# Kernel with a serial scan: a last turn with its own places for chunks 28 to 30, pairwise additions for chunk 31's sums, chunk 1's in-projection earlier

### What is the reference?

```python
x = x + layernorm(attn(layernorm(x)))          # x: 8 x 512 x 128, float32
x = x + layernorm(ffn(layernorm(x)))
# attn: x_proj = silu(x @ W_in.T); k, v, beta, q and router logits from x_proj; then a scan over 512 steps:
def step(S, inp):                              # S: 8 x 4 x 32 x 32
    # uw: softmax of the logits, the two largest kept and normalized; kn: k normalized
    retrieved = einsum('bnij,bnj->bni', S, kn)
    outer = (v - retrieved)[..., :, None] * kn[..., None, :]
    S_new = (1 - uw) * S + uw * tanh(beta[..., None] * S + outer)
    Sq = einsum('bnij,bj->bni', S_new, q_t)
    out_t = einsum('bn,bnd->bd', softmax, Sq * Sq * sigmoid(Sq))   # y = out @ W_out.T
# ffn: h = silu(w1 x) * w2 x; h = gelu(h1 h); h = gelu(h2 h); w3 h   (hidden width 512)
```

### What was edited?

In turn 31 each engine now follows a list of its own (`pe_between_last` and its three counterparts). The work of chunks 28, 29 and 30 stands at other places in it: the sums of chunk 30 at p 0 to 4, hidden layers of chunk 28 at p 5 to 10, gates and ups of chunk 29 at p 8 and 11, the out-projection of chunk 30 at p 11 and 12, the down-projection of chunk 28 at p 13, the first hidden layer of chunk 29 at p 13 to 15. The 15 multiplications with the identity that summed part of chunk 31's first half in turn 31, the 15 for its second half after it, and one large reduction on VectorE are replaced by six VectorE additions (1024, 1024, 1024, 512, 256 and 128 elements for each partition) after the scan. The lists behind turn 31 are reordered. At the start, the in-projection of chunk 1 moves from turn -1 to turn -2 (in a PSUM bank of its own), its tanh and silu to earlier places of turn -1, and chunk 0's v and beta travel in two separate transfers each way.

```diff
+                if k == -1:
+
+                    store_v_first()
+                    load_q(0)
+                    store_kn(0)
+                    store_beta_first()
+                    store_r(0)
+                    load_kn(0)
+                    load_v_first()
+                    load_beta_first()
                 if real(k + 1):
-                    load_q(k + 1)
-                    store_vb(k + 1)
-                    store_kn(k + 1)
-                    if k < 0:
-                        store_r(k + 1)
-                        load_kn(k + 1)
-                        load_vb(k + 1)
-                    else:
+                    if k >= 0:
+                        load_q(k + 1)
+                        store_vb(k + 1)
+                        store_kn(k + 1)
...
             a, b, c, d = LAST
+            residual(c)
             state_q(T - 1)
-            up_product(0, b)
-            up_product(1, b)
-            inv_sqrt(NORM_Y, c)
+            inv_sqrt(NORM_X1, c)
             inv_sqrt(NORM_O, a)
-            residual(c)
-            inv_sqrt(NORM_X1, c)
             result(a)
+            up_product(0, c)
+            up_product(1, c)
             inv_sqrt(NORM_Y, d)
+            inv_sqrt(NORM_O, b)
             residual(d)
             inv_sqrt(NORM_X1, d)
-            up_product(0, c)
-            up_product(1, c)
-            inv_sqrt(NORM_O, b)
+            result(b)
...
             squash(1, T)
-            copy_up(b)
-            sq_tanh_of(d)
-            y_norm_last(c)
-            o_norm_last(a)
             gelu1_last(b)
             x1_norm_last(c)
-            y_norm_last(d)
             copy_x1nT_last(c)
+            sq_tanh_last()
             gelu2_last(b)
-            x1_norm_last(d)
+            o_norm_last(a)
             gate(c)
             copy_up(c)
+            y_norm_last(d)
+            o_norm_last(b)
+            x1_norm_last(d)
             copy_x1nT_last(d)
+            gelu1_last(c)
             gate(d)
             copy_up(d)
-            o_norm_last(b)
-            gelu1_last(c)
             gelu1_last(d)
...
-            def sum_rest():
-
-                dve.wait_ge(q_used, T + SR)
-                nc.vector.tensor_reduce(sq_rest[:, :], Pq[:, (NC - 1) % 2, PE_SUMS:].rearrange("p j t i -> p (t i) j"),
-                                        AX.X, ALU.add).then_inc(sq_rest_ready, 1)
+            def sum_level(i, first, n, count):
+
+                par = (NC - 1) % 2
+                if i == 0:
+                    dve.wait_ge(q_used, T + SR)
+                    lo, hi = (Pq[:, par, j:j + n].rearrange("p j t i -> p (j t i)") for j in (first, first + N // 2))
+                else:
+                    dve.wait_ge(sq_t_ready, count)
+                    lo, hi = (sq_t[:, j:j + n].rearrange("p j x -> p (j x)") for j in (0, n))
+                nc.vector.tensor_tensor(sq_t[:, first:first + n].rearrange("p j x -> p (j x)"), lo, hi, ALU.add
+                                        ).then_inc(sq_t_ready, 1)
...
+            GATE_LAST_AT = (((1, 0), (1, 1), (2, 0), (2, 1), (2, 2), (3, 0), (3, 1), (3, 2)),
+                            ((9, 2), (10, 0), (10, 1), (11, 0), (11, 1), (11, 2), (12, 0), (12, 1)))
+
+            def dve_between_last(p, slot):
+                a, b, c, _ = LAST
+                at = (p, slot)
...
+                for q in range(2):
+                    if at in GATE_LAST_AT[q]:
+                        gate_product(*divmod(GATE_LAST_AT[q].index(at), 2), a + q)
...
+                if p == 13 and slot < 2:
+                    norm_stats(NORM_Y, slot, psY, y_psum, c + 1)
+                if at == (13, 2):
+                    norm_aggr(NORM_Y, c)
+                if at == (14, 2):
+                    norm_shift(NORM_Y, c)
+                if p == 14 and slot < 2:
+                    norm_stats(NORM_O, slot, tile_of(DOWN_BANK[a], 0), o_psum, a + 1)
+                if at == (15, 0):
+                    norm_aggr(NORM_O, a)
...
             blend(1, T - 1)
-            gate_products(0, b)
-            gate_products(1, b)
-            sum_rest()
-            norm_row(NORM_Y, tile_of(Y_BANK[c], 0), y_psum, c + 1, c)
-            norm_row(NORM_O, tile_of(DOWN_BANK[a], 0), o_psum, a + 1, a)
-            norm_shift(NORM_Y, c)
+            norm_row(NORM_X1, x1[:, c % X1R], x1_ready, c + 1, c)
+            sum_level(0, 0, N // 4, 0)
+            sum_level(0, N // 4, N // 4, 0)
+            sum_level(1, 0, N // 4, 2)
+            norm_shift(NORM_X1, c)
+            sum_level(2, 0, N // 8, 3)
+            sum_level(3, 0, N // 16, 4)
+            sum_level(4, 0, 1, 5)
             readout(0, 0, d)
             readout(0, 1, d)
+            norm_shift(NORM_O, a)
             readout_own(0)
             readout_own(1)
-            norm_shift(NORM_O, a)
-            norm_row(NORM_X1, x1[:, c % X1R], x1_ready, c + 1, c)
-            norm_shift(NORM_X1, c)
+            gate_products(0, c)
+            gate_products(1, c)
             norm_row(NORM_Y, tile_of(Y_BANK[d], 0), y_psum, d + 1, d)
+            norm_row(NORM_O, tile_of(DOWN_BANK[b], 0), o_psum, b + 1, b)
             norm_shift(NORM_Y, d)
             norm_row(NORM_X1, x1[:, d % X1R], x1_ready, d + 1, d)
+            norm_shift(NORM_O, b)
             norm_shift(NORM_X1, d)
-            gate_products(0, c)
-            gate_products(1, c)
-            norm_row(NORM_O, tile_of(DOWN_BANK[b], 0), o_psum, b + 1, b)
-            norm_shift(NORM_O, b)
             gate_products(0, d)
...
+            SUM_Q_LAST_AT = {0: (0, 6), 1: (6, 13), 2: (13, 20), 3: (20, 27), 4: (27, 32)}
+            H1_LAST_AT = {5: (0, 7), 6: (7, 14), 7: (14, 16)}
+            H2_LAST_AT = {8: (0, 3), 9: (3, 10), 10: (10, 16)}
+            PROJECT_LAST_AT = {11: (0, 3), 12: (3, 8)}
...
+            def pe_between_last(p):
+                a, b, c, d = LAST
+                if p in SUM_Q_LAST_AT:
+                    sum_q(c, *SUM_Q_LAST_AT[p])
+                if p in H1_LAST_AT:
+                    hidden1(a, *H1_LAST_AT[p])
+                if p == 7:
+                    down(a - 1, d)
+                    transpose_x1n(b, d)
+                if p == 8:
+                    gates_ahead(b)
+                if p in H2_LAST_AT:
+                    hidden2(a, *H2_LAST_AT[p])
+                if p == 11:
+                    ups(b, d)
+                if p in PROJECT_LAST_AT:
+                    project(c, d, *PROJECT_LAST_AT[p])
+                if p == 13:
+                    down_last(a)
+                    hidden1_ahead(b, 0, 3)
+                if p == 14:
+                    hidden1_ahead(b, 3, 8)
+                if p == 15:
+                    hidden1_ahead(b, 8, 16)
...
+                if k == -2 and p == 8:
+                    transpose_xn(1)
+                if k == -2 and p == 10:
+                    project_in(1)
...
-            down_last(a)
-            sum_q_last(1, 0, PE_SUMS)
-            hidden1_last(b, 0, half)
-            add_sum_rest()
-            hidden1_last(b, half, whole)
-            project_last(d)
-            hidden2_last(b, 0, half)
+            hidden2_last(b, 0, whole)
             transpose_x1n_last(c)
-            hidden2_last(b, half, whole)
             gates_last(c)
             ups_last(c)
+            project_last(d)
+            down_last(b)
+            hidden1_last(c, 0, whole)
             transpose_x1n_last(d)
-            down_last(b)
             gates_last(d)
             ups_last(d)
-            hidden1_last(c, 0, whole)
+            hidden2_last(c, 0, half)
             hidden1_last(d, 0, whole)
-            hidden2_last(c, 0, whole)
+            hidden2_last(c, half, whole)
             hidden2_last(d, 0, whole)
             down_last(c)
             down_last(d)
```

More of the change, by code:

```diff
@@ L139, in sandwich @@
         r_own = sb("r_own", P, B, CH)
-        sq_rest = sb("sq_rest", P, CH * NI)
+        sq_t = sb("sq_t", P, N // 2, CH * NI)
+        sq_a_end = sb("sq_a_end", P, CH * NI)
+        sq_b_end = sb("sq_b_end", P, CH * NI)
         o_st = sb("o_st", P, D)
@@ L244, in sandwich @@
         vb_stored = sem("vb_stored")
+        v_first_stored = sem("v_first_stored")
+        v_first_in = sem("v_first_in")
         r_stored = sem("r_stored")
@@ L341, in store_vb, with store_v_first, store_beta_first, load_v_first @@
                                vb_st[:, :, :].rearrange("p k (b t) -> p (k b) t", b=B)).then_inc(vb_stored, 16)
+            def store_v_first():
+                sync.wait_ge(v_staged, 1)
+                sync.dma_start(vb_d[0, 0].rearrange("b p t -> p b t"), vb_st[:, 0].rearrange("p (b t) -> p b t", b=B)
+                               ).then_inc(v_first_stored, 16)
+            def store_beta_first():
+                sync.wait_ge(beta_staged, 1)
+                sync.dma_start(vb_d[0, 1].rearrange("b p t -> p b t"), vb_st[:, 1].rearrange("p (b t) -> p b t", b=B)
+                               ).then_inc(vb_stored, 16)
+            def load_v_first():
```

(191 more changed lines are left out.)

79 lines of the change are left out of this document (41 added, 38 removed).

### What did one profiled run look like?

The page is one execution under the profiler, slowest core; times in us unless marked ns, Lnnn a source line. Parts: engine busy times, 40 slices in busy tenths (PEclk is TensorE's granted clock), DMA queues, the critical chain, the costliest instruction groups (busy, mean ns, idle before and its releaser), DMA issues.

```text
span 1254.1 us, 28736 instructions
## 1 busy us (share of the span) xinstructions
PE 966.8 (77%) x7152; PEld 847.5 (68%) x7152; DVE 1207.6 (96%) x6187; ACT 859.7 (69%) x2792; POOL 1002.2 (80%) x2107
## 2 busy tenths in 40 slices
PE   5778777777777777777777777777777777777798
PEld 4667666666666666666666666666666666666688
DVE  5999999999999999999999999999999999999992
ACT  4676677777777777777777777777777777776652
POOL 3789888888888888888888888888888888888763
PEclk9999999999999999999999999999999999999999
DMA  2411111111111101111101111101111110111000
GB/s 66 154 34 31 33 35 27 25 25 36 34 37 36 23 19 37 34 36 36 25 21 33 35 34 37 34 22 22 36 33 37 36 23 18 34 32 34 6 6 10
DMA packets 161974, 41.48 MB, mean 33 GB/s; under 512 B 134160, under 2 KB 151824, under 8 KB 161808
## 3 DMA queue, kind: packets, MB, share of 16 engines
q1 hardware_dynamic: 161536, 39.61, 14.3%
q10 hardware_dynamic: 272, 0.03, 0.0%
HBM read 28.46 MB, written 9.11 MB: 30 GB/s over the span
## 4 chain that ended last, share of the span: by engine, by line
DVE 88%; issue 8%; PE 2%; POOL 0%; ACT 0%; DMA 0%; SPq 0%; ACTq 0%; POOLq 0%
DVE Pk L917 20%; DVE S L948 19%; DVE delta L923 17%; DVE PS L931 10%; DVE PS L939 8%; DVE cst L1007 3%; DVE gate_t L1024 2%; DVE shift L1015 1%; DVE bo L968 1%; DVE cmv L1011 1%; DVE PS L961 1%; DVE xpT L1034 1%; DVE ss L1043 1%; PE PS L1573 1%; DVE usum_e L1123 1%
## 5 line engine op out<-in xcount | busy, mean ns | idle before, releaser
L478 POOL TENSOR_TENSOR bS<-S,vb_ring 128x96 f32<-128x96 f32 x1022 | 414.9, 406 | 194.6 <-DVE S L948 192.1
L640 ACT ACTIVATE G<-S,r_ring 128x96 f32<-128x96 f32 (+1 forms) x1024 | 406.3, 397 | 75.1 <-DVE S L948 14.8
L645 ACT ACTIVATE PS<-PS 128x96 f32<-128x96 f32 (+1 forms) x1024 | 267.8, 262 | 269.7 <-DVE PS L939 133.8
L1321 PE MATMUL PS<-bS,ident 128*128 128x96 f32 x1024 | 236.3, 312 | 238.7 <-DVE PS L931 235.3
L469 POOL TENSOR_TENSOR Pq<-S,q_ring 128x256 f32<-128x256 f32 x512 | 376.8, 736 | 0.7 <-DVE S L948 0.7
L1321 PEld LDWEIGHTS PS<-bS,ident 128*128 128x128 f32 x1024 | 152.5, 188 | 332.5 <-DVE PS L931 330.7
L948 DVE SCALAR_TENSOR_TENSOR S<-PS,r_ring,G 128x96 f32<-128x96 f32 (+1 forms) x1024 | 352.1, 344 | 1.6 <-ACT PS L645 1.6
L931 DVE TENSOR_TENSOR PS<-delta,PS 128x96 f32<-128x96 f32 (+1 forms) x1024 | 296.7, 290 | 1.2
L1332 PE MATMUL PS<-Pq,ident 128*128 128x128 f32 x1984 | 270.2, 279 | 30.6 <-POOL Pq L469 30.6
L917 DVE TENSOR_TENSOR Pk<-S,PS 128x96 f32<-128x96 f32 (+1 forms) x1024 | 289.6, 283 | 2.8 <-POOL Pk L459 0.7
L923 DVE TENSOR_REDUCE delta<-Pk 128x3 f32<-128x99 f32 (+1 forms) x1024 | 290.8, 284 | 1.4
(11 more groups left out here) (134 smaller groups left out, 1204.0 us busy)
## 6 DMA issues: line engine op xcount, KB each, us to landing
q_ring<-q_scratch SPq DMA_DIRECT2D x32, 256.0 KB
kn_ring<-kn_scratch SPq DMA_DIRECT2D x32, 256.0 KB, 2.9
vb_scratch<-vb_st SPq DMA_DIRECT2D x32, 128.0 KB, 4.7
vb_ring<-vb_scratch SPq DMA_DIRECT2D x32, 128.0 KB, 2.1
bo_own<-bo SPq DMA_DIRECT2D x248, 8.0 KB, 1.9
x_in<-x_dram SPq DMA_DIRECT2D x32, 64.0 KB
kn_scratch<-kn_st SPq DMA_DIRECT2D x126, 16.0 KB
out_dram<-o_st SPq DMA_DIRECT2D x31, 64.0 KB
```

Source lines behind the costliest of these rows:

```text
L478: nc.gpsimd.tensor_tensor(bS[:, HALF[h]], S[:, (g - 1) % SR, HALF[h]], vb_ring[:, c % 2, 1, HALF[h], s].unsqueeze(2).to_broadcast([P, ROWS ...
L640: nc.scalar.activation(G[:, HALF[h]], S[:, (g - 1) % SR, HALF[h]], ACT.Copy, scale=r_ring[:, c % 2, 1, s:s + 1]).then_inc(G_ready[h], 1)
L645: nc.scalar.activation(U[h], pre[h], ACT.Tanh).then_inc(U_ready[h], 1)
L1321: nc.tensor.matmul(PS[:, A, 0:ROWS[0] * N], ident[:, :], bS[:, HALF[0]].rearrange("p i j -> p (i j)"), start=False, stop=True, skip_group_ ...
```

### How fast was the old version?

| | |
|---|---|
| median of 3 runs | 1254.62 us (1254.51 to 1255.62) |
| profiled execution, its own time | 1255.98 us |
| its span in the trace | 1254.1 us |
| mean granted TensorE clock | 0.999 |
| busy: VectorE, TensorE, GpSimd, ScalarE | 96%, 77%, 80%, 69% of the span |
| chain that ended last | VectorE 88%, issue 8%, TensorE 2% |

### Faster or slower?

New time over old: 0.9972, so close to no change.

The changed kernel takes 1251.40 us (median of 8 runs, 1250.35 to 1253.15), the kernel before 1254.57 us beside it (8 runs, 1254.23 to 1256.43). The ratio is 0.9972 with a 95% interval of 0.9961 to 0.9983, so about 3.5 us of 1254.6, 2.1 to 4.9.

The account below looks back on a forecast made before the run. VectorE was taken to bound the scan, TensorE's queue the stretch behind it. 1254.6 - 6 (tail) + 2.2 + 1 (last turn) - 1 (start) = 1250.8 us, stated as 1250.6; range 1246.5 to 1254.0.

Parts of the forecast that it names:

- The tail gains about 6 us: Behind the scan: work leaves TensorE's queue, part of the time returns as idling, and the stretch shortens by about 6 us.
- the term of the work: Behind the scan: the change takes out of TensorE's queue the work that fills 10.3 us before the last chunk's projection.
- About 2.2 us on the path that bounds the scan: Turn 31: VectorE takes over eight gate products, two norms and their small pieces, lengthening the scan by about 2.2 us.
- Another 1 us: Turn 31: TensorE's denser places, seven sums between steps after a late start at p 0, may hold the scan 1 us.
- About 1 us gained: Start: stand-in multiplications before chunk 0's state addition end earlier with chunk 1's projections moved forward, gaining about 1 us.
- Each at about 1.15 us: Behind the scan: each of three VectorE additions of 1024 elements, ahead of the shift for chunk 30's rows, takes about 1.15 us.

### Why the forecast of 1250.6 us came near, with two terms wrong

The change made the kernel faster by about 3.5 us (ratio 0.9972), against a forecast of 4. The main cause is the stretch behind the scan: it fell from 42.1 to 39.0 us, because TensorE, which had worked off a full queue there, had 7.0 us less work in it (29.4 us between the last blend and its last multiplication, 36.4 before) and only 3.9 us more of waiting. No run has the moved work without the new order of the lists behind the scan, so how much of the 3.1 us either gives alone is open. The start added about 1 us, and turn 31 took 0.5 us back. The direction, the time and where the gain comes from held; that the sum came so near is luck, for the stretch behind the scan was put 2.9 us too good and turn 31 2.7 us too bad.

- **"The tail gains about 6 us": it gained 3.1.** The forecast took 10.3 us of work out of TensorE's queue and charged 3.5 us of idling before the gates plus 0.8 before chunk 31's transpose. What failed is the term of the work: 7.0 us went, not 10.3. Of chunk 29's first hidden layer, 8 of 16 calls stand at the turn's last place and run behind the scan's last state addition, so 1.4 us of it stayed behind the last blend. Another 0.4 of the 10.3 us were counted from before the last blend and 0.2 were a wait. The rest, about 1.3 us, is work that takes longer between waits than in a full queue: chunk 29's second hidden layer 3.84 us instead of 3.6, a transpose 0.33 instead of 0.11. The idle total was near, 4.1 us against 4.3, but not by its parts: before chunk 30's gates and ups it was 2.5 us and not 3.5, before chunk 31's transpose 0.8 as forecast, and another 0.8 stood where none was forecast. Less waiting at the same work would have been worth more: with two of the three additions of 1024 elements left out, and the sums so incomplete, the stretch fell to 37.6 us. Less work alone was worth nothing: with only the pairwise additions put into the kernel before, TensorE lost 3.6 us of work behind the scan and the stretch grew to 43.75 us, for it then waited 2.55 us for GpSimd's products and 2.73 us for the last chunk's readout.
- **"About 2.2 us on the path that bounds the scan", for what VectorE takes over in turn 31: it cost nothing.** Fifteen instructions more were in that turn. With these fifteen in it, and with three of chunk 30's sums on TensorE at p 0 instead of the change's six, it took 34.88 us, against 34.87 before the change. VectorE is busy for 97% of the span, but its busy spans overlap, and between an instruction of the scan and the next that needs its result there is room. The chain of waits of the kernel after, first with the place between the reduction and the outer product empty, then filled:

```profile
1192.28 0.17 DVE delta L1017
1192.46 0.26 DVE PS L1025
1192.73 0.29 DVE S L1042
...
1203.88 0.15 DVE delta L1017
1204.04 0.14 DVE cst L1106
1204.17 0.16 DVE PS L1025
1204.34 0.29 DVE S L1042
```

From reduction to blend it is 0.45 us empty and 0.46 us filled. The room is small: in the kernel before, one scratch instruction (64 columns, both inputs in SBUF) in each of fifteen places of turn 31 made it 0.9 us longer, three in each 6.9 us.
- **"Another 1 us" for TensorE's denser places in turn 31: 0.47 us.** The mechanism was right and only the size off. Nearly all of it lies in the first step, 2.76 us for 2.31, where six sums released late stand in front of a state addition; with three sums in their place the step took 2.32 us.
- **"About 1 us gained" at the start: 1.2 us in the pair of traces, 1.0 us as the mean of four with each start.** The addition of the decayed state no longer waited behind stand-in multiplications. With the start alone changed, the ratio was 0.9993 (0.9984 to 1.0003), which agrees and does not prove it.
- **"Each at about 1.15 us", an estimate for the additions of 1024 elements: 1.18 us.** But the readout's two products went from 1.29 to 2.20 us when their source moved from PSUM to SBUF, which the forecast did not have; with the pairwise additions and the source left in PSUM they took 1.29. What this costs the kernel no run separates.

### What carries over to other kernels?

Work taken off a full queue is worth its length only until the next piece of it has to wait for data: list, for each piece left, when its inputs are ready, and count idle time as part of the new sum. Count also what stands at the very end of a moved block, as half of one did here. In this scan on VectorE, an instruction that reads the previous result left room for one short independent instruction; the busy share did not show this, but the starts of the chain's instructions did.

### What did the runs show of the hardware?

- Instructions with two SBUF inputs on VectorE and work on GpSimd took longer side by side. In the changed kernel, GpSimd's timeline beside the additions reads:

```profile
1212.61 1.42 POOL L520 TENSOR_TENSOR crs<-var_eps,minus_half 128x1 f32<-128x1 f32 x1
1214.01 0.80 POOL L516 TENSOR_SCALAR var_eps<-cmv 128x1 f32<-128x1 f32 x1
1214.89 1.52 POOL L520 TENSOR_TENSOR crs<-var_eps,minus_half 128x1 f32<-128x1 f32 x1
```

  In the kernel before, the same instructions took 0.57 and 0.22 us:

```profile
1219.43 0.57 POOL L488 TENSOR_TENSOR crs<-var_eps,minus_half 128x1 f32<-128x1 f32 x1
```

  With larger work on GpSimd at the same time (two products of 256 columns, 2.39 us instead of 1.42), two additions took 3.27 us instead of 2.36. The Trainium skill, page "SBUF — State Buffer", section "Who interferes with whom", says that a VectorE instruction with two SBUF inputs contends with a GpSimd instruction that reads SBUF, and one with at most one SBUF input, outside the two-port modes, does not. The traces agree: in turn 31 the sixteen gate products, which read one input from PSUM, took 0.20 to 0.21 us each, also the ten that started while GpSimd was at work, while five of fifteen scratch instructions of the same size with both inputs in SBUF took 0.34 to 0.52 us, each of them beside a GpSimd product.
- The granted clock fell for a few microseconds at a time, to 0.5 to 0.8, at different places in different executions (58 to 64 us in one, 1190 to 1194 and 1200 to 1206 in another). At 0.5 TensorE is at 1.2 GHz. Where scan steps stood behind multiplications, they grew from 2.32 us to between 2.98 and 3.31. In the 3 us before the fall at 58 us TensorE had been busy for 2.07 us; in the changed kernel's profile it was as busy there (2.07 us) and the clock stayed at 1.00. What makes it fall is not shown.
- Two profiles can differ by 1.4 us in 1250 through the length of a turn alone, 37.12 or 37.17 us, with work that the change does not touch; profiles are best compared stretch by stretch.
